# Transformer layer with a looked-up FFN: FFN columns laid out by chunk, moments of x on ScalarE, six products on GpSimd

## The chip, the cores and the metric

The kernel runs on one core of a Trainium2 chip. The metric is the time of one execution on the device in microseconds. Engines are called as in the profile: PE (matmuls), DVE (VectorE), ACT (ScalarE), POOL (GpSimd), SP (which here issues all DMAs).

## What is computed

The input x has 2048 tokens of 256 values. The reference, cut to what matters:

```python
LN(x) = (x - mean) / sqrt(var + 1e-5)
def attn(x):                        # 16 heads of 16, 64 latent keys
    Q = x @ Wq.T + bq;  V = x @ Wv.T + bv
    logits = einsum('bhtd,lhd->bhtl', Q, latent) / 4
    top, at = top_k(logits, 4)
    weighted = sum(softmax(top) * latent[at])
    return (weighted + V) @ Wo.T + bo
def ffn(x):                         # weights lut[idx], 16 values, 688 hidden columns
    h = silu(x @ gate.T) * (x @ up.T)
    return h @ down.T
x = x + LN(attn(LN(x)))
x = x + LN(ffn(LN(x)))
```

## The kernel before

**Tiling.** Eight groups g of 256 tokens, each of two tiles t of 128 tokens. Matrices are split in a high and a low fp32r part (hi, lo), and a product is three matmuls, hi x hi, hi x lo, lo x hi (`split3`). The high part is a copy of PSUM by ACT. In groups 0 to 4 PE then takes the high part off in PSUM (`take_off`: x_rest, q_rest, attn_rest, weights_rest) and ACT copies the rest; later DVE subtracts.

**One group.** POOL normalises x (norm_x), PE turns it (turn_x), ACT and PE make hi and lo, q(g), logits(g, t) into PSUM LP[t], ACT copies them to lg[t]. DVE finds the eight largest of each head (top; four pads are larger than all, so m8[4:8] are the top four), POOL subtracts the largest (shift_top into e4, shift into pr), ACT takes exps, POOL scales them by the reciprocal sum, DVE writes a mark over the top four in a copy of lg (mark, MATCH_REPLACE8) and multiplies: `pr = (marked == MARK) * pr` (probs). PE turns pr (turn_probs), ACT copies it (probs_turned), PE weighs the latents on top of v(g) in bank X (weigh), attn_out(g), squares and a power on POOL give the norm, DVE adds (add_attn). Then the FFN: turn_residual, six chunks f of gate_up(g, f) into GU[f % 2], tanh on ACT, gate and hidden on DVE, hhi on ACT (h_hi), hlo on POOL (h_lo), down(g, f) adding up in Y, squares_down, add_down, store. Chunk 5 has 48 hidden columns, the others 128.

**Looking up the FFN weights.** All weights stand side by side in `WALL` = 4352 columns, cut in nine pieces of 512 (the last 256). For each piece SP loads the indices (3 slots), ACT converts them (convert), DVE makes four one-hots (one_hot(i, s)), PE multiplies twelve times for each (look_up(i, s), banks GU[0] and GU[1] in turn), ACT writes fhi and flo (ffn_weights_hi, _lo). Gate and up lie by row chunk c first, so gate_up(0, 0) waits for all nine pieces (`s_flo, NP`). The down columns are centred: DVE sums them (centre_down), as it does for wo (centre_wo).

**Order.** Each engine runs a list of calls written out by hand or by a planner; every call waits on counting semaphores. PE's list mixes look-ups with the attention of groups 0 to 3 and starts gate_up(0, 0) after weights_rest(8). The moments of x are DVE's (moments_x, bn_stats), in four loads of 1, 1, 2 and 4 groups; POOL makes the power (rstds_x). DVE also makes the low parts of wq, the latent blocks and wv.

Of the kernel before, what the change touches and what calls it, by code (L numbers as in the profile page):

```python
# [13 lines left out]
P = 128  # L14
T = 2048
D = 256
# [23 lines left out]
MARK = -3.0e38  # L40
BO_LO = 32
PW = 512
PIECES = [(a, min(PW, WALL - a)) for a in range(0, WALL, PW)]
NP = len(PIECES)
FIRST_DOWN = KC * GUW // PW
# [6 lines left out]
LOADS = [(0, 1), (1, 1), (2, 2), (4, 4)]  # L52


def build(nc, x_d, wq_d, bq_d, wv_d, bv_d, wo_d, bo_d, lb_d, lw_d, lut_d, idx_d, out_d):
    ctx = ExitStack()
    with ctx:
# [47 lines left out]
        EPS_OF = {"a": EPS, "r": EPS, "d": 4 * EPS}  # L105
# [4 lines left out]
        ss = {k: sb(f"ss_{k}", [P, G * NT]) for k in EPS_OF}  # L110
        ve = {k: sb(f"ve_{k}", [P, G * NT]) for k in "xard"}
        rstd = {k: sb(f"rstd_{k}", [P, G * NT]) for k in "xard"}
        sum_o = sb("sum_o", [P, KC + 1])
        nm_o = sb("nm_o", [P, KC + 1])
        sum_d = sb("sum_d", [P, NC])
# [11 lines left out]
        e4 = [sb(f"e4_{t}", [P, H, K_TOP]) for t in range(NT)]  # L127
# [35 lines left out]
        s_wlo = sem("weights_lo_made")  # L163
        s_sum = sem("output_sums_found")
        s_cen = sem("output_means_found")
# [14 lines left out]
        s_mv = sem("moments_x")  # L180
        s_ss = {k: sem(f"squares_summed_{k}") for k in EPS_OF}
# [44 lines left out]

        N_WQ, N_LB, N_WV, N_WO, N_BO = 1, 2, 3, 4, 5
# [10 lines left out]
        def down_blocks(i):  # L238

            a, w = PIECES[i]  # L240
            cut = min(max(KC * GUW - a, 0), w)
            return cut, [((a + lo - KC * GUW) // D, lo) for lo in range(cut, w, D)]

        def bank_of(i):

            return GU[i % 2][:, :, :].rearrange("p u n -> p (u n)")
# [47 lines left out]
        def _(pe):  # L294
# [32 lines left out]
            def q(g):  # L327
                pe.wait_ge(s_xTlo, g + 1)
                if g == 0:
                    pe.wait_ge(s_wlo, N_WQ)  # L330
# [14 lines left out]
            def logits(g, t):  # L345
                if t == 0:
                    pe.wait_ge(s_qlo, g + 1)
                    if g == 0:
                        pe.wait_ge(s_wlo, N_LB)
# [19 lines left out]
            def v(g):  # L369
                if g:  # L370
                    pe.wait_ge(s_rTlo, g)
                else:
                    pe.wait_ge(s_wlo, N_WV)
# [19 lines left out]
            def attn_out(g):  # L393
                pe.wait_ge(s_alo, g + 1)
                if g == 0:
                    pe.wait_ge(s_one, 1)
                    pe.wait_ge(s_wlo, N_BO)
# [11 lines left out]
            def gate_up(g, f):  # L409
                k = NC * g + f  # L410
                if f == 0:
                    pe.wait_ge(s_rTlo, g + 1)
                    if g == 0:
                        pe.wait_ge(s_flo, NP)
                after(pe, s_h, k - 1)
                for u in range(2 if f < FC else 1):
                    for c in range(KC):
                        at = c * GUW + (2 * f + u) * P
# [4 lines left out]
            def down(g, f):  # L423
                if f == 0:
                    after(pe, s_y, g)
                pe.wait_ge(s_hlo, NC * g + f + 1)
                if g == 0 and f == NC - 1:
                    pe.wait_ge(s_pad, 1)
                at = KC * GUW + f * D
                for t in range(NT):  # L430
                    last = split3(Y[:, t, :], [w[:, f, t * P:(t + 1) * P] for w in (hhi, hlo)],
                                  [w[:, at:at + D] for w in (fhi, flo)], f == 0 and t == 0, f == NC - 1)
                last.then_inc(s_dn, 1)

            def look_up(i, s):

                w = PIECES[i][1]
                if s == 0:
                    if i == 0:
                        pe.wait_ge(s_pick, 1)  # L440
                    after(pe, s_flo, i - 1)
# [8 lines left out]
            def weights_rest(i):  # L450
# [3 lines left out]
                if i + 1 == NP:  # L454
                    pe.wait_ge(s_pad, 1)
# [36 lines left out]
            attn_rest(0)
            weights_rest(2)
            attn_out(0)
            q(2)
            look_up(3, 0)
            q_rest(2)
            look_up(3, 1)
            look_up(3, 2)
            look_up(3, 3)  # L500
            look_up(4, 0)
            weights_rest(3)
            look_up(4, 1)
            logits(2, 0)
            look_up(4, 2)
            logits(2, 1)
            turn_probs(1, 0)
            look_up(4, 3)
            turn_residual(0)
            look_up(5, 0)  # L510
            look_up(5, 1)
            turn_x(3)
            weights_rest(4)
            look_up(5, 2)
            v(1)
            look_up(5, 3)
            look_up(6, 0)
            turn_probs(1, 1)
            look_up(6, 1)
            look_up(6, 2)  # L520
            weights_rest(5)
            look_up(6, 3)
            weigh(1)
            look_up(7, 0)
            look_up(7, 1)
            weights_rest(6)
            x_rest(3)
            look_up(7, 2)
            attn_rest(1)
            look_up(7, 3)  # L530
            q(3)
            attn_out(1)
            look_up(8, 0)
            q_rest(3)
            look_up(8, 1)
            look_up(8, 2)
            weights_rest(7)
            look_up(8, 3)
            logits(3, 0)
            logits(3, 1)  # L540
            weights_rest(8)
            gate_up(0, 0)
            gate_up(0, 1)
            gate_up(0, 2)
            turn_probs(2, 0)
            turn_residual(1)
            down(0, 0)
            turn_x(4)
            gate_up(0, 3)
            v(2)  # L550
            gate_up(0, 4)
            down(0, 1)
            gate_up(0, 5)
            down(0, 2)
            down(0, 3)
            turn_probs(2, 1)
            gate_up(1, 0)
            weigh(2)
            gate_up(1, 1)
            attn_rest(2)  # L560
            gate_up(1, 2)
            x_rest(4)
            attn_out(2)
# [1389 lines left out]
```

## Time and profile before

| | us |
|---|---|
| median of 3 runs | 260.11 (260.0 to 260.18) |
| profiled execution | 259.64 |
| its span, first to last instruction | 257.9 |
| busy: PE / DVE / ACT / POOL | 223.5 / 213.5 / 167.3 / 157.3 |
| granted TensorE clock, mean | 0.978 |

The span leaves out 1.7 us around it. Busy PE time is that of pipelined matmuls, whose durations overlap.

### The profile page before, as it was taken

How to read it: one execution, taken by the hardware profiler on the slowest of the kernel's cores; microseconds unless marked ns; L12 is line 12 of the kernel's file. 1: busy time of each engine (PE TensorE's matmuls, PEld its weight loads, DVE VectorE, ACT ScalarE, POOL GpSimd, SP SyncE). 2: the span in 40 equal slices, each digit the busy share in tenths (PEclk: the TensorE clock that was granted, in tenths of full speed). 3: DMA queues.
4: the chain of work that ended last, by engine and by line, in shares of the span. 5: the costliest groups of instructions: out<-in, count | busy, mean ns of one | idle time of the engine just before them, and what ended most of it. 6: DMA issues, size and time to landing. Idle time of an engine off the chain costs nothing.

```text
span 257.9 us, 6246 instructions
## 1 busy us (share of the span) xinstructions
PE 223.5 (87%) x2088; PEld 188.2 (73%) x2088; DVE 213.5 (83%) x1081; ACT 167.3 (65%) x370; POOL 157.3 (61%) x197
## 2 busy tenths in 40 slices
PE   0187674769999988999998999999999999999991
PEld 0144363435564777989887998998999899899991
DVE  5175999998998989999999999999999997246341
ACT  0539884598878777577957677687577567265431
POOL 5330367795610649887696369769938967246351
PEclk9999989599999999999999999999999999999998
DMA  6999999142200000000010100001001001001011
GB/s 165 249 224 276 277 209 224 32 108 56 84 5 3 0 3 1 0 3 5 0 41 4 41 3 0 4 0 44 3 0 43 1 3 41 3 0 44 0 41 41
DMA packets 8099, 14.69 MB, mean 57 GB/s; under 512 B 1282, under 2 KB 7044, under 8 KB 7044
## 3 DMA queue, kind: packets, MB, share of 16 engines
q1 hardware_dynamic: 8068, 14.30, 22.5%
q8 instruction: 16, 0.26, 0.4%
q14 instruction: 15, 0.12, 0.2%
HBM read 12.20 MB, written 2.10 MB: 55 GB/s over the span
## 4 chain that ended last, share of the span: by engine, by line
PE 61%; DVE 18%; ACT 8%; issue 5%; POOL 4%; DMA 2%; SPq 1%; POOLq 0%; DVEq 0%; ACTq 0%
PE GU L298 7%; PE GU L300 6%; PE GU L299 6%; PE GU L445 5%; DVE m L1183 5%; PE Y L298 4%; DVE marked L1193 4%; PE LP L356 4%; PE Y L299 3%; PE Y L300 3%; PE LP L365 3%; PE X L298 3%; PE X L300 3%; PE X L299 3%; DMA idx<-idx_in 2%
## 5 line engine op out<-in xcount | busy, mean ns | idle before, releaser
L298 PE MATMUL GU<-rThi,fhi 128*128 128x256 f32 x176 | 50.7, 288 | 0.8 <-ACT flo L710 0.7
L1193 DVE MATCH_REPLACE8 marked<-m,lg 128x64 f32<-128x64 f32 x256 | 50.4, 207 | 0.0
L299 PE MATMUL GU<-rTlo,fhi 128*128 128x256 f32 x176 | 49.5, 281 | 0.0
L300 PE MATMUL GU<-rThi,flo 128*128 128x256 f32 x176 | 49.4, 281 | 0.0
L1727 POOL TENSOR_TENSOR hlo<-gates,hhi 128x256 fp32r<-128x256 f32 (+1 forms) x48 | 36.3, 759 | 17.3 <-ACT hhi L700 17.0
L1720 POOL TENSOR_TENSOR pr<-pr,r 128x1024 f32<-128x1024 f32 x16 | 32.6, 2039 | 9.5 <-ACT pr L745 7.3
L1183 DVE MAX8 m<-lg 128x8 f32<-128x68 f32 x256 | 37.7, 214 | 0.5 <-ACT lg L740 0.4
L298 PEld LDWEIGHTS GU<-rThi,fhi 128*128 128x128 f32 x176 | 33.1, 188 | 2.0 <-issue 1.6
L1232 DVE TENSOR_SCALAR hot<-rep 128x2048 bf16<-128x2048 bf16 (+1 forms) x36 | 26.0, 730 | 9.9 <-ACT rep L812 9.9
L299 PEld LDWEIGHTS GU<-rTlo,fhi 128*128 128x128 f32 x176 | 33.1, 188 | 0.1
L300 PEld LDWEIGHTS GU<-rThi,flo 128*128 128x128 f32 x176 | 33.1, 188 | 0.0
L445 PE MATMUL GU<-hot,pick 128*32 128x512 bf16 (+1 forms) x432 | 28.5, 390 | 3.4 <-DVE hot L1232 3.3
L1706 POOL TENSOR_TENSOR pr<-lg,m 128x1024 f32<-128x1024 f32 x16 | 31.0, 1940 | 0.0
L700 ACT ACTIVATE hhi<-gates 128x256 fp32r<-128x256 f32 (+1 forms) x48 | 19.7, 415 | 15.5 <-DVE gates L1224 15.4
L1216 DVE SCALAR_TENSOR_TENSOR gates<-gates,GU 128x256 f32<-128x256 f32 (+1 forms) x48 | 19.8, 412 | 12.0 <-ACT gates L797 11.4
L797 ACT ACTIVATE gates<-GU 128x256 f32<-128x256 f32 (+1 forms) x48 | 18.2, 381 | 17.6 <-PE GU L300 17.3
L298 PE MATMUL Y<-fhi,hhi 128*128 128x256 f32 x96 | 28.8, 300 | 0.4 <-DVE idx L1152 0.3
L299 PE MATMUL Y<-flo,hhi 128*128 128x256 f32 x96 | 27.1, 282 | 0.0
L300 PE MATMUL Y<-fhi,hlo 128*128 128x256 f32 x96 | 26.9, 281 | 0.0
L1209 DVE SCALAR_TENSOR_TENSOR pr<-marked,pr 128x1024 f32<-128x1024 f32 x16 | 23.6, 1474 | 0.3
L445 PEld LDWEIGHTS GU<-hot,pick 128*32 128x32 bf16 x432 | 9.8, 98 | 15.5 <-issue 8.0
L1713 POOL TENSOR_TENSOR e<-m 128x64 f32<-128x64 f32 x16 | 6.3, 396 | 24.1 <-DVE m L1183 24.0
(131 smaller groups left out, 628.7 us busy)
## 6 DMA issues: line engine op xcount, KB each, us to landing
idx<-idx_in SPq DMA_DIRECT2D x32, 256.0 KB, 10.7
out<-idx SPq DMA_DIRECT2D x8, 256.0 KB, 2.1
x<-x_in SPq DMA_DIRECT2D x1, 1024.0 KB, 17.7
x<-x_in SPq DMA_DIRECT2D x2, 256.0 KB, 4.8
x<-x_in SPq DMA_DIRECT2D x1, 512.0 KB, 13.3
idx<-idx_in SPq DMA_DIRECT2D x4, 128.0 KB, 3.2
pT<-wq_in SPq DMA_DIRECT2D x1, 256.0 KB, 6.2
pT<-lb_in SPq DMA_DIRECT2D x1, 256.0 KB, 6.2
```

Of the source, the lines that this page charges most:

```text
L298: pe.matmul(out, lh, rh, start=first, stop=False, skip_group_check=True)
L299: pe.matmul(out, lh, rl, start=False, stop=False, skip_group_check=True)
L300: return pe.matmul(out, ll, rh, start=False, stop=last, skip_group_check=True)
L445: last = pe.matmul(bank_of(i)[b * RB:(b + 1) * RB, 0:w], pick[:, s, p, :], hot[:, s, b, 0:w], start=s == 0 and p == 0, stop=s == STEPS - 1 ...
L1183: last = dve.max(m8[t][:, h, :], lg[t][:, h, :])
L1193: last = dve.match_replace(marked[t][:, h, :], m8[t][:, h, :], lg[t][:, h, 0:L], MARK)
L1209: dve.scalar_tensor_tensor(pr[t][:, :, :], marked[t][:, :, :], MARK, pr[t][:, :, :], ALU.is_equal, ALU.mult).then_inc(s_pr[t], 1)
L1216: dve.scalar_tensor_tensor(ga[0:rows, f % 2, :], th[0:rows, f % 2, :], 1.0, GU[f % 2][0:rows, 0, :], ALU.add, ALU.mult).then_inc(s_ga, 1)
L1232: dve.tensor_scalar(hot[:, s, :, 0:w], rep[i % 2][:, :, 0:w], float(NB * s), None, ALU.is_equal)\
L1706: pool.tensor_tensor(pr[t][:, :, :], lg[t][:, :, 0:L], m8[t][:, :, K_TOP:K_TOP + 1].broadcast_to([P, H, L]), ALU.subtract)\
L1720: pool.tensor_tensor(pr[t][:, :, :], pr[t][:, :, :], r4[t][:, :].rearrange("p (h a) -> p h a", a=1).broadcast_to([P, H, L]), ALU.mult)\
L1727: pool.tensor_tensor(hlo[0:rows, f, :], h32[0:rows, f % 2, :], hhi[0:rows, f, :].bitcast(F32), ALU.subtract).then_inc(s_hlo, 1)
```

## The change

- Gate and up columns are laid out chunk f first. Pieces 0 to 4 are the five whole chunks, piece 5 (256 wide) is the tail chunk, 6 to 8 are down. gate_up(0, f) waits only for the pieces that it reads. Even pieces below 6 are built in GU[1], the others in Y, so GU[0] is free for gate_up; the order puts gate_up(0, 0) to (0, 5) among the look-ups. down(0, 0) waits for all pieces.
- Tail of down: its low rows go to partitions 64 and up of the fhi block, and hhi is copied a second time to there, so two matmuls per tile do for three.
- Moments of x for groups 1 to 7 on ACT, by group (mean_x, squares_x); centre_down and centre_wo on ACT; low parts of wq, blocks and wv on POOL. The table parts on DVE follow the moments of group 0, POOL normalises before it builds the stationaries, and ACT has one small instruction at the start (first_table).
- For both tiles of groups 0 to 2 (POOL_PICKS): shift subtracts in place in lg, mark works on shifted values and writes 1.0, POOL multiplies pr by marked (all other marks are negative or zero), and the copy of the turned probabilities uses Relu.
- The order of all four engines' lists is a new one. SP's list stays.

```diff
-PIECES = [(a, min(PW, WALL - a)) for a in range(0, WALL, PW)]
+PIECES = [(a, PW) for a in range(0, KC * FC * 2 * P, PW)] + [(KC * FC * 2 * P, KC * P)] \
+    + [(a, PW) for a in range(DOWN, WALL, PW)]
+POOL_PICKS = {(0, 0), (0, 1), (1, 0), (1, 1), (2, 0), (2, 1)}
...
 def bank_of(i):
-    return GU[i % 2][:, :, :].rearrange("p u n -> p (u n)")
+    return (GU[1][:, :, :] if own_bank(i) else Y[:, :, :]).rearrange("p u n -> p (u n)")
...
 def gate_up(g, f):
...
-        if g == 0:
-            pe.wait_ge(s_flo, NP)
+    if g == 0:
+        pe.wait_ge(s_flo, max(f, LAST_OWN if f % 2 else 0) + 1)
...
 def down(g, f):
...
+        if g == 0:
+            pe.wait_ge(s_flo, NP)
...
+        for t in range(NT):
+            for i, w in enumerate((hhi, hlo)):
+                last = pe.matmul(Y[:, t, :], w[:, f, t * P:(t + 1) * P], fhi[:, at:at + D],
+                                 start=False, stop=i == 1, skip_group_check=True)
...
+def first_table():
+    act.wait_ge(s_id, 2)
+    act.activation(sq["a"][:, 0, 0:1], ident[:, 0:1], ACT.Copy)
...
 def logits(g, t):
+    if by_pool(g - 1, t):
+        act.wait_ge(s_ex, NT * (g - 1) + t + 1)
...
+               ACT.Relu if by_pool(g, t) else ACT.Copy).then_inc(s_pTs, 1)
...
+def mean_x(g):
+    act.wait_ge(s_x[load_of(g)], 16)
+    after(act, s_ss["x"], g - 1)
+    for t in range(NT):
+        at = NT * g + t
+        last = act.activation(sq["x"][:, t, :], x[:, at, :], ACT.Copy, scale=-1.0 / D,
+                              accum_out=nm[:, at:at + 1])
+    last.then_inc(s_nm, 1)
+def squares_x(g):
+    act.wait_ge(s_nm, g)
+    squares("x", lambda t: x[:, NT * g + t, :], g, True)
...
 def h_hi(g, f):
+    if f == FC:
+        act.activation(hhi[TU:TU + rows, f, :], h32[0:rows, f % 2, :], ACT.Copy)
...
+def centre_down(i):
+    act.wait_ge(s_used, STEPS * (i + 1))
+    for f, lo in down_blocks(i):
+        act.activation(flo[:, a + lo:a + lo + D], bank_of(i)[:, lo:lo + D], ACT.Copy, scale=-1.0 / D,
+                       accum_out=nm_d[:, f:f + 1]).then_inc(s_cen, 1)
...
 def mark(g, t, k):
+    values, mark = (e4, KEEP) if by_pool(g, t) else (m8, MARK)
-        dve.wait_ge(s_top, NT * g + t + 1)
+        dve.wait_ge(s_sh if by_pool(g, t) else s_top, NT * g + t + 1)
...
+def probs(g, t):                                  # on gpsimd, groups 0 to 2
+    pool.wait_ge(s_sc, NT * g + t + 1)
+    pool.wait_ge(s_marked, NT * g + t + 1)
+    pool.tensor_tensor(pr[t][:, :, :], pr[t][:, :, :], marked[t][:, :, :], ALU.mult).then_inc(s_pr[t], 1)
+def wq_lo():
+    pool.wait_ge(s_whi, N_WQ)
+    low(wlo[:, 0, :, :], w32[:, 0, :, :], whi[:, 0, :, :], s_wlo["wq"])
```

The lists' new order, cut to what is spoken of:

```
PE:   ... weights_rest(3) look_up(4,1) attn_rest(0) x_rest(2) look_up(4,2) attn_out(0) q(2) look_up(4,3) ...
      ... look_up(6,3) weigh(1) gate_up(0,0) attn_rest(1) gate_up(0,1) weights_rest(6) ... gate_up(0,5)
      look_up(8,0) .. look_up(8,3) v(2) weigh(2) weights_rest(8) gate_up(1,0) ... down(0,0) ...
ACT:  first_table xT_hi(0) convert(0) xT_lo(0) wq_hi blocks_hi mean_x(1) squares_x(1) convert(1) q_hi(0)
      ffn_weights_hi(0) q_lo(0) ffn_weights_lo(0) convert(2) ... probs_turned(0,1) mean_x(5)
      ffn_weights_hi(3) squares_x(5) attn_hi(0) ...
POOL: rstds_x0 norm_x(0) stationaries wq_lo blocks_lo rstds(x,1) norm_x(1) wv_lo shift_top(0,0) shift(0,0)
      shift_top(0,1) shift(0,1) scale_exps(0,0) rstds(x,2) scale_exps(0,1) probs(0,0) norm_x(2) probs(0,1)
      rstds(x,3) shift_top(1,0) rstds(x,4) shift(1,0) norm_x(3) shift_top(1,1) rstds(x,5) scale_exps(1,0)
      shift(1,1) rstds(a,0) probs(1,0) scale_exps(1,1) rstds(r,0) probs(1,1) norm_residual(0) ...
```

## Rows read from the trace of the kernel before

**Rows 1.** The page: busy time by engine, and PE in 40 slices.
```profile
PE 223.5 (87%) x2088; PEld 188.2 (73%) x2088; DVE 213.5 (83%) x1081; ACT 167.3 (65%) x370; POOL 157.3 (61%) x197
...
PE   0187674769999988999998999999999999999991
```

**Rows 2.** Windows: stretch, us, busy of each engine (instructions), clock, DMA.
```profile
13.50:62.00 48.50, 35.36 (x324) 21.95 (x328) 42.31 (x213) 34.25 (x55) 27.27 (x23) 0.89 0.80 184
62.00:94.00 32.00, 31.07 (x412) 18.31 (x403) 29.76 (x133) 25.53 (x49) 11.70 (x12) 1.00 0.07 19
94.00:108.00 14.00, 13.25 (x108) 12.57 (x109) 13.53 (x85) 9.14 (x21) 13.06 (x15) 1.00 0.00 1
94.00:248.60 154.60, 152.16 (x1327) 143.65 (x1328) 134.82 (x709) 101.81 (x258) 110.51 (x139) 1.00 0.04 13
```

**Rows 3.** Timeline of PE: start, us, line, out<-in; 12 matmuls apart.
```profile
243.79 0.28 PE L298 MATMUL GU<-rThi,fhi 128*128 128x256 f32 x1
...
245.21 0.28 PE L298 MATMUL GU<-rThi,fhi 128*128 128x256 f32 x1
```

**Rows 4.** Timeline of POOL and PE at the end.
```profile
250.62 0.73 POOL L1727 TENSOR_TENSOR hlo<-gates,hhi 48x256 fp32r<-48x256 f32 x1 [1.20 <-ACT hhi L700]
...
251.45 0.34 PE L298 MATMUL Y<-fhi,hhi 128*128 128x256 f32 x1
```

**Rows 5.** Timeline of PE and ACT at the start.
```profile
9.20 1.09 PE L305 MATMUL LP<-ident,xn 128*128 128x128 f32 x4 [9.20 <-POOL xn L1688]
...
9.38 1.28 ACT L812 ACT_TABLE_LOAD   x1 [9.38 <-DMA idx<-idx_in]
10.67 2.00 ACT L812 ACTIVATE rep<-idx,nv 128x2048 bf16<-128x2048 int32 x1
```

**Rows 6.** Timeline of ACT, then groups by form (busy us, mean ns).
```profile
62.98 0.50 ACT L773 ACTIVATE squares_r<-x,nm 128x256 bf16<-128x256 f32 x1
63.38 0.19 ACT L773 ACTIVATION_READ_ACCUMULATOR squares_r<-x,nm 128x1 f32 x1
63.47 0.50 ACT L773 ACTIVATE squares_r<-x,nm 128x256 bf16<-128x256 f32 x1
...
66.80 1.03 ACT L740 ACTIVATE lg<-LP 128x1024 f32<-128x1024 f32 x1 [1.04 <-PE LP L356]
67.80 2.00 ACT L812 ACTIVATE rep<-idx,nv 128x2048 bf16<-128x2048 int32 x1
69.71 1.01 ACT L758 ACTIVATE pT<-LP 128x1024 f32<-128x1024 f32 x1
...
L773 ACT ACTIVATE squares_a<-X 128x256 bf16<-128x256 f32 x16 | 6.0, 382 | 4.3 <-PE X L300 4.2
```

**Rows 7.** Page, costliest groups: busy us, mean ns | idle before.
```profile
L1720 POOL TENSOR_TENSOR pr<-pr,r 128x1024 f32<-128x1024 f32 x16 | 32.6, 2039 | 9.5 <-ACT pr L745 7.3
...
L1706 POOL TENSOR_TENSOR pr<-lg,m 128x1024 f32<-128x1024 f32 x16 | 31.0, 1940 | 0.0
...
L1209 DVE SCALAR_TENSOR_TENSOR pr<-marked,pr 128x1024 f32<-128x1024 f32 x16 | 23.6, 1474 | 0.3
```

**Rows 8.** Timelines of ACT and PE at the replay's checkpoints.
```profile
21.67 0.84 ACT L716 ACTIVATE qlo<-LP,bqv 128x256 fp32r<-128x256 f32 x2
...
47.06 1.32 PE L365 MATMUL LP<-ident,pr 128*128 128x128 f32 x5 [1.93 <-DVE pr L1209]
...
56.97 0.39 PE L399 MATMUL X<-bo,ones 128*128 128x256 f32 x1 [0.45 <-ACT alo L716]
...
80.24 1.07 PE L385 MATMUL X<-pT,lw 128*32 128x256 f32 x16
...
92.85 0.38 PE L312 MATMUL GU<-fhi,neg 128*128 128x256 f32 x1
```

**Rows 9.** Page, one-hots; then their line alone (duration min/median/max).
```profile
L1232 DVE TENSOR_SCALAR hot<-rep 128x2048 bf16<-128x2048 bf16 (+1 forms) x36 | 26.0, 730 | 9.9 <-ACT rep L812 9.9
...
L1232 DVE TENSOR_SCALAR hot<-rep x36: 361/682/1884, 12.7 to 88.4; 128x2048 bf16<-128x2048 bf16 x32, 128x1024 bf16<-128x1024 bf16 x4
```

More of the change, by code:

```diff
@@ L524, in _ @@
+            attn_out(1)
+            q(3)
             look_up(7, 0)
             look_up(7, 1)
-            weights_rest(6)
-            x_rest(3)
+            q_rest(3)
             look_up(7, 2)
-            attn_rest(1)
+            gate_up(0, 2)
+            logits(3, 0)
             look_up(7, 3)
-            q(3)
-            attn_out(1)
+            logits(3, 1)
+            turn_probs(2, 0)
+            gate_up(0, 3)
+            turn_probs(2, 1)
+            turn_x(4)
+            gate_up(0, 4)
@@ L547, in _ @@
+            attn_rest(2)
+            x_rest(4)
+            gate_up(1, 1)
+            q(4)
+            attn_out(2)
             down(0, 0)
[L548 to L551, printed above, removed]
+            q_rest(4)
             down(0, 1)
-            gate_up(0, 5)
+            gate_up(1, 2)
             down(0, 2)
+            logits(4, 0)
             down(0, 3)
[L556 to L559, printed above, removed]
@@ L906, in _ @@
             ffn_weights_hi(5)
-            probs_turned(1, 1)
-            convert(8)
-            ffn_weights_lo(5)
+            probs_turned(1, 0)
+            ffn_weights_lo(5)
+            mean_x(6)
+            squares_x(6)
+            mean_x(7)
+            squares_x(7)
+            rT_hi(0)
+            top_exps(2, 0)
+            convert(8)
+            probs_turned(1, 1)
+            exps(2, 0)
+            top_exps(2, 1)
+            centre_down(6)
+            attn_hi(1)
+            xT_hi(3)
@@ L910, in _ @@
             ffn_weights_hi(6)
-            xT_hi(3)
-            attn_hi(1)
+            tanh(0, 0)
+            attn_lo(1)
+            tanh(0, 1)
             ffn_weights_lo(6)
             xT_lo(3)
-            top_exps(2, 0)
-            attn_lo(1)
-            exps(2, 0)
+            exps(2, 1)
+            squares_attn(1)
             q_hi(3)
+            h_hi(0, 0)
+            q_lo(3)
+            h_hi(0, 1)
+            tanh(0, 2)
+            logits(3, 0)
+            squares_residual(1)
@@ L931, in _ @@
[L931 to L943 removed]
+            h_hi(0, 3)
+            rT_hi(1)
+            tanh(0, 5)
+            top_exps(3, 0)
+            exps(3, 0)
+            centre_down(8)
+            top_exps(3, 1)
@@ L971, in _ @@
             probs_turned(3, 1)
+            exps(4, 0)
+            tanh(1, 3)
+            top_exps(4, 1)
             h_hi(1, 3)
+            tanh(1, 4)
+            attn_hi(3)
+            xT_hi(5)
             h_hi(1, 4)
-            exps(4, 0)
             tanh(1, 5)
+            attn_lo(3)
+            exps(4, 1)
+            tanh(2, 0)
+            squares_attn(3)
             h_hi(1, 5)
-            attn_hi(3)
-            top_exps(4, 1)
-            xT_hi(5)
-            tanh(2, 0)
-            attn_lo(3)
@@ L1021, in _ @@
-            logits(6, 1)
-            tanh(3, 3)
-            probs_turned(5, 0)
+            probs_turned(5, 1)
             rT_hi(4)
             top_exps(6, 0)
-            probs_turned(5, 1)
+            h_hi(3, 1)
+            tanh(3, 2)
+            exps(6, 0)
+            top_exps(6, 1)
+            tanh(3, 3)
+            h_hi(3, 2)
+            exps(6, 1)
             h_hi(3, 3)
-            exps(6, 0)
+            attn_hi(5)
+            xT_hi(7)
             tanh(3, 4)
-            top_exps(6, 1)
@@ L1057, in _ @@
-            top_exps(7, 1)
+            tanh(4, 5)
             h_hi(4, 4)
-            attn_hi(6)
-            exps(7, 1)
-            tanh(4, 5)
             squares_attn(6)
@@ L1449, in _ @@
-            top(3, 1, 1)
-            hidden(0, 5)
             top(3, 1, 2)
```

1111 lines of the change are left out of this document (549 added, 562 removed).

## Prediction, made before the changed kernel was run

> **What bounds the kernel now.** I read the page first, for shares and slices [rows 1]: PE is busy 87% of 257.9 us and from the ninth slice on at 9 or more in nearly every one; DVE follows with 83%. Then the stretches [rows 2], which are the core of the matter. From 62 to 94 us PE is busy 31.07 of 32.00, from 94 to 248.6 us 152.16 of 154.60. What is taken from another engine there gives nothing. From 13.5 to 62 us PE is busy only 35.36 of 48.50, and DVE 42.31: there PE waits for the attention of group 0 and for one-hots. So the change can gain in three ways: by reaching the full stretch with more PE work done, by issuing fewer matmuls in it, by closing its holes (0.93 + 2.44 us). The rate of a full PE is read from twelve matmuls of 256 columns in a row: 245.21 - 243.79 = 1.42, so 0.118 each [rows 3]; the 280 ns durations overlap.
>
> **Fewer matmuls.** The tail chunk of the down product has 48 rows. The change lays its low part beside the high one in one block, so two matmuls per tile take the place of three: 2 per group, 16 in all. Fourteen lie in the full stretch: 14 x 0.118 = 1.65 us. The last two lie in the tail: tanh of the last chunk, hhi, hlo until 250.62 + 0.73 = 251.35, then the last product at 251.45 [rows 4]. ACT has one copy more ahead of this hhi, the 0.4 of hhi itself less 0.1 of overlap; the last product then starts 0.3 later and is 0.24 shorter. Tail: +0.1. In the other groups the copy lies under a full PE; uncovered it would be 8 x 0.3.
>
> **The start.** Before, DVE makes the table's parts ahead of the moments of x, the turn starts at 9.20, ACT loads its table at 9.38 when the first indices land, and converts at 10.67 [rows 5]. After, the moments come first, Pool normalises before it builds the stationaries and has two memsets less, and the table load is put at 1.5 us, where ACT is idle. By hand: turned x at 8.4, its high part done at 9.0, the conversion at 9.4, 1.3 us earlier. Some of it is taken back on ACT, where the moments of group 1 stand before the second conversion.
>
> **What ACT gets.** Means and squares of x for groups 1 to 7: 28 passes with accumulator. The nearest row is squares_r, 0.50 plus a read of 0.19, but two of them start 63.47 - 62.98 = 0.49 apart [rows 6]: 28 x 0.49 = 13.7 us. Bounds: 0.37, squares_a by the same reckoning, gives 10.4; 0.69, no overlap, gives 19.3. Centring of the down pieces 6 x 0.37 and of wo 4 x 0.5: 4.2. Then I counted ACT's queue in the new order from its first conversion to the low part of piece 8, each from its by-form row less 0.1 of overlap (the conversion: 69.71 - 67.80 = 1.9) [rows 6]: 9 conversions 16.3; high and low parts of looked-up pieces 10.3; logits, exps, turned probabilities and small exps 7.4 + 6.7 + 5.5 + 1.3 = 20.9; splits of x, residual, q and attention 6.0 + 10.2; weights 3.1; squares 3.5; tanh and hhi 4.7; new work 17.9. Sum 92.9, so not before 10 + 92.9 = 102.9 us. DVE's same count is about 79 (36 one-hots 21, four groups of maxima 17.5, seven tiles of marks 22, the rest 18) and Pool's about 67 (each of seven tiles shift, scaling and small ones 4.2, six products, the rest 26): ACT becomes the bound of the first 105 us.
>
> **What DVE and Pool exchange.** DVE loses the moments of seven groups, three splits, the centring, and six products of mean 1.47 (8.8) [rows 7], some 26 us in all. Pool gains six products. The trace has none on Pool with two full inputs and this result; shift (1.94) and scaling (2.04 in the mean) are nearest. I take 1.94, 11.6 us; the ends are 1.2, DVE's lowest, and 2.9, half again: 4 us less or 6 more on Pool, whose 67 of 105 leave room for either. Three splits of 512 columns each: 1.1, halfway down from 1.94 for 1024, with 0.7 and 1.94 as ends; q(0) waits for the first of them until 13.7 and for its one-hots longer. Marks of the first three groups now wait for Pool's shift (s_sh) instead of s_top. Behind them in DVE's queue stand the marks' followers and one-hots; the look-ups stand behind those. Copies of the next logits wait also for the exps, which read the shifted lg.
>
> **Replay**, each queue in its new order, rows' durations, no time for a semaphore, against the rows of before [rows 8]:
> - low part of q(0): 19.5 against 21.67.
> - group 0: top done 27.8 and 29.9; shift(0,0) 30.1, so its marks, at 32.1, do not wait. ACT is never free from 16 on, and gives exps at 35.1 and 36.6; Pool scales until 39.9, products 41.9 and, after norm_x(2), 45.0. The second turn starts at 45.0 against 47.06.
> - attn_out(0): 56.4 against 56.97. It hardly moves, because ACT's queue puts two means, a conversion and piece 3 ahead of attn_hi(0). But PE has seven look-up steps of 0.76 (5.3 us) more behind it.
> - group 1: shift(1,0) waits for squares_x(4) through rstds in Pool's queue until 51.5, shift(1,1) until 59.3: this takes part of the 5.3 back through DVE's marks.
> - weigh(1): 77.2 against 80.24, with the half piece already spent (4 steps x 0.32 = 1.3): 1.7 net.
> - turn of piece 8's rest done: 104.7, ACT's last low part 108.3. Before, it ends at 92.85 + 0.38; the work now ahead of it is 66 matmuls of gate_up(0) and 12 of v(2) (9.2), turns and weigh(2) (3.8), plus holes 0.65 and 0.75 [rows 2, 8]: 93.2 + 13.0 + 1.4 = 107.6. Gain 2.9.
>
> The replay lets squares follow their mean at once; they wait for the accumulator's read, 0.19 [rows 6], some seven times: 1.4 off. I take 1.5. Gate_up(0) among the look-ups thus fills little by itself: PE was full there already. It matters only where look-ups wait for ACT.
>
> **Sum.** Against the profiled execution: 259.64 (span 257.9 and 1.7 around it) - 1.5 - 1.65 + 0.1 = 256.6. The median shown is 260.11, 0.47 above it: 257.0 us.
>
> **The Trainium skill against rows.** One-hots last 682 ns in the median and 1884 at most [rows 9], in two sizes. The skill, "SBUF — State Buffer", section Who interferes with whom, says that DVE instructions of a two-port mode and Pool's share a port pair, and that the second waits for the whole of the first; the long ones agree with that in kind. By the rows, all 36 lose 26.0 - (32 x 0.68 + 4 x 0.36) = 2.8 us [rows 9]; a Pool busier by a third makes it 3.7, on DVE, which has room. By the rule at its worst, each meets a Pool instruction of 1.94 and waits 1.2: 43 us. I go by the rows and keep the worst as a rival.
>
> **Rivals.**
> *ACT's queue is late* (other side). It has 92.9 us of work in 98, each wait pushes all behind it: look-up banks, tanh, attn_hi. For it: the count, and that a fixed order fits only if the durations behind it do. Against: in the replay ACT is the last of the engines at nearly every meeting, so the others wait for it and not it for them. Decisive point: over 4.5 us of waits beyond the replay's 5.4 eats 2.9 + 1.55. At twice the replay's: 260.1 + 5.4 - 4.45 = 261.1.
> *Only the matmuls count*: waits eat the early gain, 260.1 - 1.55 = 258.6. For it: PE is full from 62 on, and attn_out(0) does not move.
> *DVE's relief counts in full*: on its chain from 24.7 to 49.5 stand centring 2.4, a split 0.6, moments 2.1, products 2.4, with the start 1.3: 8.8, so 249.8. Against: ACT's queue.
> *Relu needs another table.* The trace shows one table load for Copy, Identity, Exp, Tanh and Square [rows 5], no Relu. Two loads of 1.28 for each of six: 15.4 us on the engine that bounds, about 272. The skill, "ScalarE: Activation LUTs", Table sets, says that relu stands in every set; by it this costs nothing.
> *The port pair* binds DVE: its 79 us before piece 8 may grow by 26 until they reach 105; beyond, up to 43 - 26 = 17 late, 274.
>
> **Chances.** The replay's case (253.5 to 258): 0.50. Only matmuls (258 to 259.6): 0.18. No change (within 0.2%, 0.5 us, which is about what can be told from none here): 0.06. ACT late: 0.17. DVE's relief in full: 0.06. Relu 0.02, port pair 0.01. Faster 0.74, same 0.06, slower 0.20. The range 253.5 to 261.0 leaves out 0.06 below and some 0.12 above.
>
> **What would show it.** In the profile after: ACT busy 185 to 200 us, near 9 or more in the slices from 16 to 100 us; DVE about 187, Pool about 172; PE about 220; one table load; first conversion of ACT at 9.4; attn_out(0) near 56 with piece 4 begun; piece 8's rest near 106; three lines of 80 matmuls of Y and one of 32, no longer 96 thrice; holes of PE after 106 of 3 us or less. Wrong if attn_out(0) comes later than 59 or PE has holes of several us between 60 and 106, or if a new order opens holes after 106, which I have not replayed.

## The result: 253.0 us, and the profile after

The changed kernel takes 253.01 us in the median of four runs (252.63 to 253.55), the kernel before 260.06 beside it (259.79 to 260.18): a ratio of 0.9732, 95% interval 0.9712 to 0.9752. That is 7.1 us less, where 3.1 were forecast, and just below the range's lower end of 253.5. Run again later, it gave 252.89 (0.9718, 0.9692 to 0.9745). The profiled execution took 253.55 with a span of 251.8, so 6.1 less than the profiled one of before.

The page after, the rows that answer to [rows 1], with the granted clock:

```profile
PE 223.7 (89%) x2072; PEld 189.5 (75%) x2072; DVE 203.1 (81%) x1024; ACT 185.9 (74%) x455; POOL 182.2 (72%) x215
...
PE   0399952989699999999999999999999999999991
...
ACT  2669899999999969797876866786587684465541
POOL 5280569999999979958897897599669965175451
PEclk9999977699959999999999999999999999999998
```

ACT and Pool now stand at 9 in the slices from 38 to 74 us. The windows, for [rows 2]:

```profile
13.50:62.00 48.50, 39.86 (x404) 24.51 (x396) 42.53 (x200) 44.76 (x101) 34.35 (x34) 0.89 0.88 196
62.00:94.00 32.00, 29.00 (x302) 21.00 (x303) 29.08 (x151) 28.47 (x69) 29.91 (x25) 0.89 0.01 2
94.00:108.00 14.00, 14.00 (x146) 11.48 (x147) 13.07 (x76) 12.45 (x34) 13.08 (x15) 1.00 0.01 3
108.00:240.00 132.00, 132.00 (x1168) 125.81 (x1168) 108.34 (x567) 90.79 (x235) 95.57 (x120) 1.00 0.04 14
```

The first stretch holds 4.5 us more of busy PE, the second 2.1 less, and from 94 to 240 us PE shows no hole. The second stretch also has another clock: granted 0.89 where it was 1.00 before. PE is busy 4.83 of 7.20 us up to 69.2, then the granted clock is 0.50, the lower level of 1.2 GHz, until 76.05:

```profile
62.00:69.20 7.20, 4.83 (x70) 3.22 (x70) 6.29 (x37) 7.20 (x13) 6.69 (x6) 1.00 0.01 2
69.25:76.05 6.80, 6.21 (x37) 4.33 (x41) 6.80 (x27) 6.64 (x22) 6.63 (x9) 0.50 0.00 0
```

When the same kernel was profiled again, the lower level ended at 73.3. That execution was 0.2 us behind at 69.4, and 0.8 ahead from 76 us on: 36 look-up matmuls and the wait behind them took 2.45 us (73.79 to 76.24) where the first execution took 3.06 for the matmuls alone (73.99 to 77.05).

The checkpoints on PE's timeline, for [rows 5, 8, 4]:

```profile
7.14 1.09 PE L328 MATMUL LP<-ident,xn 128*128 128x128 f32 x4 [7.14 <-POOL xn L1735]
...
43.49 1.97 PE L388 MATMUL LP<-ident,pr 128*128 128x128 f32 x8 [4.51 <-POOL pr L1770]
48.07 1.19 PE L388 MATMUL LP<-ident,pr 128*128 128x128 f32 x6
...
57.46 0.39 PE L422 MATMUL X<-bo,ones 128*128 128x256 f32 x1 [0.56 <-ACT alo L752]
79.32 1.07 PE L408 MATMUL X<-pT,lw 128*32 128x256 f32 x16
80.32 0.39 PE L321 MATMUL GU<-rThi,fhi 128*128 128x256 f32 x1
105.82 0.50 PE L335 MATMUL Y<-fhi,neg 128*128 128x512 f32 x1
...
242.22 0.29 PE L323 MATMUL GU<-rThi,flo 128*128 128x256 f32 x1
...
245.55 0.39 PE L464 MATMUL Y<-fhi,hhi 128*128 128x256 f32 x1 [0.21 <-POOL hlo L1782]
```

The start on ACT's timeline, for [rows 5]: one table load in the whole execution, so Relu brought none.

```profile
0.71 1.28 ACT L732 ACT_TABLE_LOAD   x1 [0.71 <-PEq L2033]
...
9.41 2.00 ACT L872 ACTIVATE rep<-idx,nv 128x2048 bf16<-128x2048 int32 x1 [0.55 <-DMA idx<-idx_in]
```

Costliest groups of the page, for [rows 7, 9]:

```profile
L1331 DVE TENSOR_SCALAR hot<-rep 128x2048 bf16<-128x2048 bf16 (+1 forms) x36 | 36.4, 1029 | 9.6 <-ACT rep L872 9.6
...
L1775 POOL TENSOR_TENSOR pr<-pr,r 128x1024 f32<-128x1024 f32 x16 | 31.7, 1983 | 5.5 <-ACT pr L786 5.4
...
L388 PE MATMUL LP<-ident,pr 128*128 128x128 f32 x128 | 19.0, 297 | 4.9 <-POOL pr L1770 4.5
```

One-hots last 1029 ns in the mean, 730 before: 10.4 us more on DVE, not the 0.9 that I had for a busier Pool. By my count DVE lost some 26 us of work; its busy time is only 10.4 lower, 213.5 to 203.1, where I had put 187. Pool is busy 182.2 us for the 172 forecast.

**Where the 6.1 us came from.** The cut is the last rest matmul of the look-ups, weights_rest(8), since behind it both kernels have the same work but for what was moved. Before, from there to the last gate/up matmul: 248.61 - 92.85 = 155.76; after, 242.34 - 105.82 = 136.52 (242.34 is the last start and one pitch of 0.12). The work moved ahead of the cut, counted on the new timeline by starts (gate_up(0) 8.4, v(2) 1.6, turned probabilities of group 2 1.7, turns 0.7, weigh(2) 1.0, rounded), is 13.5. Before the cut, the old kernel with that work and its two holes of 0.65 and 0.71 would stand at 92.85 + 13.5 + 1.36 = 107.7, and the new one is 1.9 earlier. Behind it: 155.76 - 13.5 - 1.36 - 136.52 = 4.4, of which 14 matmuls are 1.7 and the hole at 139.53 in the old kernel, 1.10 <-DVE xTlo, another 1.1. The split hangs on the 13.5: the 66 matmuls of gate_up(0) are 8.4 with short waits among them and 7.8 at 0.118 each. Distances between starts show about 1.0 more in short waits that overlapping durations hide; 0.5 has no row. The tail is 0.2 longer.

### The profile page after: what moved, and what is told of

It reads as the page before. It is cut to its first block, busy times and chain, and to the rows that moved or that the text cites. A ratio compares the mean times of both kernels' runs of the same rounds, so it can differ in the third digit from the quotient of the medians.

```text
span 251.8 us, 6276 instructions
## 1 busy us (share of the span) xinstructions
PE 223.7 (89%) x2072; PEld 189.5 (75%) x2072; DVE 203.1 (81%) x1024; ACT 185.9 (74%) x455; POOL 182.2 (72%) x215
## 4 chain that ended last, share of the span: by engine, by line
PE 68%; ACT 3%; DVE 1%; issue 0%; POOL 0%; POOLq 0%; DVEq 0%; ACTq 0%
PE GU L321 9%; PE GU L323 8%; PE GU L322 8%; PE LP L388 5%; PE Y L321 4%; PE Y L478 4%; PE LP L379 4%; PE Y L322 3%; PE Y L323 3%; PE X L321 3%; PE X L408 3%; PE X L322 3%; PE X L323 3%; PE Y L464 2%; PE X L328 2%; PE LP L328 1%
## 5 line engine op out<-in xcount | busy, mean ns | idle before, releaser
L1331 DVE TENSOR_SCALAR hot<-rep 128x2048 bf16<-128x2048 bf16 (+1 forms) x36 | 36.4, 1029 | 9.6 <-ACT rep L872 9.6
L1292 DVE MATCH_REPLACE8 marked<-m,lg 128x64 f32<-128x64 f32 x160 | 31.7, 214 | 0.0
L321 PE MATMUL Y<-fhi,hhi 128*128 128x256 f32 x80 | 23.5, 293 | 0.3 <-DVE idx L1249 0.3
L388 PE MATMUL LP<-ident,pr 128*128 128x128 f32 x128 | 19.0, 297 | 4.9 <-POOL pr L1770 4.5
L322 PE MATMUL Y<-flo,hhi 128*128 128x256 f32 x80 | 22.6, 282 | 0.0
L323 PE MATMUL Y<-fhi,hlo 128*128 128x256 f32 x80 | 22.5, 281 | 0.0
L388 PEld LDWEIGHTS LP<-ident,pr 128*128 128x128 f32 x128 | 16.0, 154 | 6.9 <-POOL pr L1770 5.8
L1323 DVE TENSOR_TENSOR gates<-gates,GU 128x256 f32<-128x256 f32 (+1 forms) x48 | 20.0, 416 | 0.8
L478 PE MATMUL Y<-hot,pick 128*32 128x512 bf16 (+1 forms) x288 | 19.5, 401 | 0.0
L1755 POOL TENSOR_TENSOR pr<-lg,m 128x1024 f32<-128x1024 f32 x10 | 19.4, 1942 | 0.0
```

What stands on the lines that cost most here:

```text
L321: pe.matmul(out, lh, rh, start=first, stop=False, skip_group_check=True)
L322: pe.matmul(out, lh, rl, start=False, stop=False, skip_group_check=True)
L323: return pe.matmul(out, ll, rh, start=False, stop=last, skip_group_check=True)
L388: last = pe.transpose(LP[t][:, j * P:(j + 1) * P], pr[t][:, 2 * j:2 * j + 2, :].rearrange("p h l -> p (h l)"), ident[:, :])
L478: last = pe.matmul(bank_of(i)[b * RB:(b + 1) * RB, 0:w], pick[:, s, p, :], hot[:, s, b, 0:w], start=s == 0 and p == 0, stop=s == STEPS - 1 ...
L1292: last = dve.match_replace(marked[t][:, h, :], values[t][:, h, :], lg[t][:, h, 0:L], mark)
```

## The experiments

Each is the changed kernel but for the edit, unless said otherwise. "Cut" is the start of weights_rest(8), "end" the end of the last gate/up matmul, both on PE's timeline; the changed kernel has 105.82 and 242.34 (105.00 and 241.47 when run again, so a cut is good to some 0.8). The ratios are to the kernel before.

### Which engine bounds the first 105 us

**ACT without the moments of x** of groups 1 to 7 (mean_x and squares_x do nothing; mean zero and a constant power stand in, so the output is not the layer's).

```diff
 def mean_x(g):
+    return
 def squares_x(g):
+    return
```

> The changed kernel without the means and squares of x on ACT for groups 1 to 7: constants stand in their place, so ACT has 13.7 us less before 75 us and the output is that of another norm. Nothing is given to another engine. The changed kernel takes 253.0. Theory ACT (its queue is the bound of the first 75 us, as the replay says): PE's holes before 75 us, some 11 us, close by more than half, 243 to 247. Theory DVE (DVE, with one-hots that wait for Pool, is the bound): 251 to 253. Theory Pool (the chain shift, scaling, product): 250 to 253.

252.36 us, 0.9708 (0.967 to 0.9747), cut 104.84. ACT is busy 12.4 us less and the kernel gains 0.6, no more than executions differ. ACT alone is not the bound.

**DVE without half of the marks** of groups 0 to 2 (half of the heads keep a mark of one everywhere).

```diff
-for h in range(4 * k, 4 * k + 4):
+for h in range(4 * k, 4 * k + (4 if k % 2 or not by_pool(g, t) else 0)):
```

> The changed kernel with half of the marks of groups 0 to 2 left out (8 of 16 heads in six tiles, 48 x 0.19 = 9.1 us of DVE before 90 us); the marks there are a constant one. Theory DVE: 246 to 249. Theory ACT: 251.5 to 253. Theory Pool: a little earlier products, 251 to 253.

252.18 us, 0.9693 (0.9667 to 0.9718), cut 104.64. DVE has 9.1 us of marks less, but its one-hots grew from 36.4 to 42.7 us:

```profile
L1331 DVE TENSOR_SCALAR hot<-rep 128x2048 bf16<-128x2048 bf16 (+1 forms) x36 | 42.7, 1206 | 8.4 <-ACT rep L872 8.3
```

**Pool with the product of one head** in place of sixteen (the rest is left unmasked).

```diff
-pool.tensor_tensor(pr[t][:, :, :], pr[t][:, :, :], marked[t][:, :, :], ALU.mult)
+pool.tensor_tensor(pr[t][:, 0:1, :], pr[t][:, 0:1, :], marked[t][:, 0:1, :], ALU.mult)
```

> The changed kernel with Pool's six products cut to one head of 16 (six times 1.98 becomes some 0.3: 10 us of Pool less); the other heads keep weights outside the top four. Theory Pool: 246 to 249. Theory ACT or DVE: 251 to 253; if one-hots wait for Pool's products, their mean of 1029 ns falls towards 900 and DVE gains a few us, of which theory DVE would see 1 to 3 in the time.

253.5 us, 0.9744 (0.9708 to 0.978), cut 105.42: nothing gained, with ACT busy 35.25 of the 36 us from 38 to 74. The sign that was looked for on DVE did come: one-hots fall from 1029 to 890 ns in the mean and DVE's busy time from 203.1 to 198.3, so Pool's products do lengthen them; it is worth nothing in the time while ACT is full.

**Both, ACT without moments and Pool with one head** (the two edits above together, with their outputs).

> Both leavings-out at once: no means and squares of x on ACT for groups 1 to 7, and Pool's six products cut to one head. Each alone moved the changed kernel by less than 1 us. Theory of two level bounds (ACT's queue, and Pool with DVE behind its port): together they give 4 to 8 us, 245 to 249. Theory of something else that bounds (loads of indices until 46 us, conversions, semaphores): 251.5 to 253.

249.16 us, 0.9575 (0.9549 to 0.9601), cut 101.38. The two alone give 0.6 and nothing (253.5 against 253.0), together 3.8, just under the 4 to 8 forecast. The windows from 38 to 94 us, without moments first, then with one head:

```profile
38.00:94.00 56.00, 46.63 (x485) 31.83 (x486) 54.80 (x285) 44.12 (x83) 54.34 (x48) 0.88 0.32 69
38.00:94.00 56.00, 46.49 (x480) 31.39 (x481) 49.23 (x283) 52.49 (x124) 39.63 (x47) 0.89 0.30 65
```

With ACT light, DVE (54.80) and Pool (54.34) are full; with Pool light, ACT (52.49) is. So there are two bounds at nearly one height: ACT's queue, and DVE with Pool; who takes one down meets the other. Which of DVE and Pool binds with ACT light is not told apart: ACT light together with half of the marks was not run.

### What the moves of work bring

**Products back on DVE.** The calls of probs of groups 0 to 2 return to DVE's list, each one or two calls behind the tile's last mark; shift, marks and the copy of the turned probabilities take their old form again.

```diff
-POOL_PICKS = {(0, 0), (0, 1), (1, 0), (1, 1), (2, 0), (2, 1)}
+POOL_PICKS = set()
```

> One part of the change undone: the six products of groups 0 to 2 go back to DVE, with marks of the old value that wait for the maxima alone, unshifted logits and Copy. The rest, the new order too, stays; each product stands in DVE's list one or two calls behind the last mark. DVE has 7 to 9 us more, Pool 11.9 less. Theory DVE: 255 to 259. Theory ACT: 252.5 to 254. Theory Pool: 250 to 252. Mean of a one-hot falls below 950 ns if Pool's products lengthen them.

256.87 us, 0.987 (0.9841 to 0.9899), cut 109.56, 3.7 later.

**Moments back on DVE** of groups 1 to 7.

```diff
-mean_x(1)                # ACT, and so on to squares_x(7)
-squares_x(1)
+moments_x(1)             # DVE, and so on to moments_x(3)
```

> One part undone: the moments of x for groups 1 to 7 go back to DVE, by load, with one power on Pool for each load. ACT has 13.7 us less, DVE 8 to 9 more, Pool some 5 less. If DVE and Pool's port is as level a bound as ACT: 252.5 to 255. If ACT alone: 246 to 250. If DVE alone: 258 to 261.

257.56 us, 0.9879 (0.9845 to 0.9913), cut 110.56, 4.7 later: between the ranges of the theories, none of which had it.

**Both back on DVE**, the two edits above together: what is left of the change is the layout by chunk, the order, the start and the tail.

> The changed kernel with both moves of work undone: the x moments and the products of the first three groups are on DVE as before, so that the FFN layout by chunk, its order, the start and the two-matmul tail are what is left of the change. Theory A (the two moves are separate gains, both through DVE's part of the first 105 us): the losses of the two single undoings add up, 3.9 us for the products and 4.6 for the moments, so 253.0 + 8.5 = 261.5, a ratio near 1.005, and the last look-up's rest at about 114 us. Theory B (DVE is the bound once either move is undone, so that the second undoing is only partly paid again by ACT and Pool becoming free): 258.5 to 260. If the new order alone were worth the gain: 254 to 256.

256.74 us, 0.9872 (0.9838 to 0.9907), cut 109.96. That is below both theories, and nearest to the third range, 254 to 256: the second undoing costs nothing at all. Both moves together bring 3.8 us, and either alone none. Layout, order, start and tail by themselves bring 3.5 us against the kernel before (260.25 beside it), 1.9 by the profiled executions. In these all of it is won behind the cut: the cut lies 2.2 us behind the 107.7 of the old kernel with the moved work, and the stretch from cut to end is 136.52, as in the changed kernel. Busy time in the pages, first the version with both undone, then that with only the products undone, then that with only the moments undone:

```profile
PE 221.8 (87%) x2072; PEld 187.9 (73%) x2072; DVE 208.0 (81%) x1064; ACT 173.7 (68%) x399; POOL 166.0 (65%) x198
```

```profile
PE 224.1 (88%) x2072; PEld 189.6 (74%) x2072; DVE 206.8 (81%) x1030; ACT 186.0 (73%) x455; POOL 168.7 (66%) x209
```

```profile
PE 221.3 (86%) x2072; PEld 186.8 (73%) x2072; DVE 208.6 (81%) x1058; ACT 173.8 (68%) x399; POOL 179.7 (70%) x204
```

A single move takes instructions from DVE but hardly any busy time (208.0 to 206.8 or 208.6), above all because one-hots grow from 27.7 us to 31.5 or 35.5. From 38 to 94 us DVE is busy 55.19 of 56 us with both undone, 54.18 with the products undone and 54.37 with the moments undone, so it is full in all three. Only with both is DVE's busy time lower (203.1). Why the one-hots grow already when only moments leave DVE isn't told apart by these runs.

### The mask in place of eight replacements

**One comparison per tile on DVE** (is_ge with the fourth largest) in place of sixteen MATCH_REPLACE8, groups 0 to 2; all else as changed.

```diff
 def mark(g, t, k):
...
+if k == 0:
+    fifth = (e4 if by_pool(g, t) else m8)[t][:, :, 7:8].broadcast_to([P, H, L])
+    dve.tensor_tensor(marked[t][:, :, :], lg[t][:, :, 0:L], fifth, ALU.is_ge).then_inc(s_marked, 1)
+return
```

> The changed kernel with one is_ge mask on DVE in place of eight match_replace in the first three groups (about 13 us of DVE work less), moments on ACT and products on Pool as changed. Theory A (ACT's queue and the DVE/Pool pair are two bounds of nearly the same height in the first 105 us): ACT stays full, so 252 to 253, as when half of the marks was left out (252.2). Rival: DVE's work is the bound, and half or more of the 13 us comes off: 246 to 248.

256.34 us, 0.9851 (0.9819 to 0.9883), cut 108.42: DVE's work falls and the kernel is 3.4 us slower than the changed one. Both theories fell. The answer for the tile marked, and PE's longest wait:

```profile
L1298 DVE TENSOR_TENSOR marked<-lg,e x6: 1224/1242/3419, 35.3 to 87.5; 128x1024 f32<-128x1024 f32 x6
L1779 POOL TENSOR_TENSOR pr<-pr,marked x6: 2352/2474/2847, 42.5 to 94.0; 128x1024 f32<-128x1024 f32 x6
```

```profile
PE LP L392 <- POOL pr L1779: 6.6, 2, 6.4
```

The six comparisons take 11.2 us together (1866 ns in the mean), not the 7.4 of their median. DVE is busy only 44.2 of the 56 us from 38 to 94 (52.9 and 54.0 in the two executions of the changed kernel), Pool 54.5 (52.4 and 53.3), and the product for the second turn starts at 47.30 where it was 45.42. Rows of POOL, DVE and POOL again show how the 1.9 us begin:

```profile
36.88 1.90 POOL L1784 TENSOR_TENSOR pr<-pr,r 128x1024 f32<-128x1024 f32 x1 [2.74 <-DVE r L1312]
...
37.02 2.84 DVE L1298 TENSOR_TENSOR marked<-lg,e 128x1024 f32<-128x1024 f32 x1
...
38.87 1.04 POOL L1735 TENSOR_SCALAR ve_x<-ss_x 128x2 f32<-128x2 f32 x1
```

The scaling starts 0.6 later than in the changed kernel, since DVE's reciprocals stand behind a comparison; the next comparison starts inside the scaling and takes 2.84 us for 1.22; and Pool's small instruction behind it, 0.19 in the changed kernel, takes 1.04, until that comparison ends. The first product takes 2.80 for 2.35. So Pool ends later although DVE has less to do.

**The mask, and the moments on DVE** (the edits above together).

> The mask, and the x moments back on DVE (ACT has 15 us of passes less in the first 105 us), products on Pool. Theory A (ACT's queue and the DVE/Pool pair near one height): below the version with both back on DVE (251.6) if the pair has room, 249 to 251. Rival: the pair is the bound once ACT is free, and the products on Pool slow it through waits on the port: 252 or more.

256.42 us, 0.9856 (0.9795 to 0.9917), from four runs between 254.92 and 258.02: by its interval not told from the last one, and as the rival had it (252 or more). ACT is free there (7.60 of 12 us from 38 to 50), DVE and Pool are not (12.00 of 12 each).

**The mask, with moments and products on DVE.**

> A version that is meant to lighten both level bounds: in groups 0 to 2 one comparison on DVE of the logits with the fourth largest (one instruction of 128x1024, about 1.2 us) takes the place of 16 value loads and replacements (3.1 us), which pays for the moments of x and for the six products on DVE. Against the changed kernel ACT has 13.7 us less, POOL some 17 less, DVE 8 + 8.8 - 11.4 = 5 more, less what its one-hots wait less. Theory of two level bounds: 249 to 252. If DVE alone bounds then: 254 to 257.

251.55 us, 0.969 (0.9654 to 0.9727), cut 103.42, inside the first range. On top of the version with both back on DVE the mask brings 5.2 us by the medians, 4.7 by the ratios; on top of the changed kernel it costs 3.4. Pool's products are the difference. This is the fastest whole version of the study; against the changed kernel, 253.0, its interval overlaps, so that it is the better of the two is likely, not shown.

**The changed kernel once more.**

> The changed kernel unaltered, on the same chip as the three others, so that they can be set against it directly: ratio to the kernel before 0.971 to 0.975, time 252.6 to 253.6, the last look-up's rest at 105.8 and the last gate/up matmul's end at 242.3.

252.89 us, 0.9718 (0.9692 to 0.9745), cut 105.00 and end 241.47.

### Order, layout, start and tail

**Three matmuls for the tail chunk** again, with the low rows in flo and one copy of hhi.

```diff
-for i, w in enumerate((hhi, hlo)):
-    last = pe.matmul(Y[:, t, :], w[:, f, t * P:(t + 1) * P], fhi[:, at:at + D], ...)
+last = split3(Y[:, t, :], [w[:, f, t * P:(t + 1) * P] for w in (hhi, hlo)],
+              [w[:, at:at + D] for w in (fhi, flo)], False, True)
```

> One part of the changed kernel undone: the last down chunk is three matmuls per tile again, its low part stands in flo, and ACT's second copy of hhi is gone. Theory of the full PE: 14 x 0.118 = 1.65 us more, less 0.1 in the tail, against the changed kernel's 253.0: 254.5. If PE is not the bound behind 75 us: 253.0.

255.4 us, 0.9805 (0.9787 to 0.9824), cut 106.05. From cut to end 138.26 against 136.52: 1.74, as 14 x 0.118 = 1.65 had said. The medians differ by 2.4; the profiled executions by 1.8, which is this 1.74, 0.2 more at the cut and 0.2 less in the tail. The other 0.6 is the spread between executions.

**The start undone** on DVE, ACT and Pool.

```diff
 # ACT
-first_table()
-xT_hi(0)
 convert(0)
-xT_lo(0)
...
+xT_hi(0)
+xT_lo(0)
```

On DVE moments_x(0) stands one call later, on Pool stationaries before the norm.

> The start of the changed kernel undone: no early table load, ACT converts first, DVE makes the table's parts ahead of the moments of x, POOL the stationaries ahead of the first norm. Theory of loads (the second indices land at 16.7 whatever the start does, and ACT waits 1.86 us for them in the changed kernel): 253.0 to 253.5. Theory of the replay (1.3 us at the start is carried on by ACT's queue): 254 to 254.5.

254.65 us, 0.9808 (0.9775 to 0.9842), cut 106.74 and end 243.39. By the medians 1.6 us more; at the cut 0.9 or 1.7 later and at the end 1.0 or 1.9, against the changed kernel's two profiled executions. What the start gives is carried to the end.

**Group 0's FFN behind the look-ups**: gate_up(0, 0) to (0, 5), with their tanh, gates and hhi on the other engines, after weights_rest(8).

```diff
 weigh(1)
-gate_up(0, 0)
 attn_rest(1)
...
 weights_rest(8)
+gate_up(0, 0)
+gate_up(0, 1)
```

> The changed kernel with the group 0 calls of gate_up, tanh, gate, hidden, h_hi and h_lo moved behind the last look-up on every engine, between the calls of group 4's attention; the column layout and all else stays. It is what the layout by chunk permits, undone. Theory of the prediction (gate_up among the look-ups fills little, PE has other work): 253 to 255. Theory layout (it fills holes of PE that otherwise stay open before 75 us or opens new ones among the look-ups): 256 to 260.

262.43 us, 1.0091 (1.0057 to 1.0126): 9.4 us slower than the changed kernel, and beyond both theories. The cut comes at 102.40, only 3.4 earlier although 8.4 us of work left (2.6 earlier than in the second execution of the changed kernel). The other 5.0 are holes and short waits that this work had filled. From 76 us to the cut PE is busy 22.31 of 26.40 us; in the changed kernel, with that work, 29.80 of 29.80. The longest on PE's timeline:

```profile
80.61 0.50 PE L335 MATMUL X<-ahi,neg 128*128 128x512 f32 x1 [1.21 <-ACT ahi L752]
81.82 0.49 PE L335 MATMUL Y<-fhi,neg 128*128 128x512 f32 x1 [0.72 <-ACT fhi L892]
...
96.82 2.77 PE L478 MATMUL Y<-hot,pick 128*32 128x512 bf16 x48 [0.71 <-ACT flo L746]
```

Behind the cut, 147.92 stand against 136.52 + 8.4, so 3.0 more are lost there. The place that I gave the moved calls is mine, and part of the cost may be that order's.

**Kernel before, low part of x(5) ahead of probs(4, 0)** in DVE's list, which aims at the hole at 139.53.

```diff
+xT_lo(5)
 probs(4, 0)
-xT_lo(5)
```

> The kernel before with one call moved: on DVE, xT_lo(5) stands ahead of probs(4, 0) and sums(4, 1), not behind them. It is to show whether PE's largest hole of the second half (1.10 us at 139.5, ended by DVE's xTlo) reaches the end. Theory of the full PE: 1.0 to 1.2 us less than before, 258.9 to 259.1. Theory of other slack: the hole opens again further on, 260.0.

259.59 us against 260.28, 0.998 (0.9963 to 0.9997). From cut to end 155.12 instead of 155.76. The hole is gone, and 0.64 of its 1.10 with it.

**Kernel before, with the changed kernel's order behind weights_rest(8)** on every engine; PE's list as an example:

```diff
 turn_probs(2, 0)
+gate_up(0, 3)
+turn_probs(2, 1)
+turn_x(4)
+gate_up(0, 4)
 turn_residual(1)
...
-turn_x(4)
-gate_up(0, 3)
```

> The kernel before, edits and all, whose four lists run as they were up to the last weights_rest (on POOL up to rstds(a, 1)); behind that every call that is left comes in the order of the changed kernel. Only the order of the second half differs. Theory order (the changed kernel's second half has no holes and fewer short waits, which the prediction left out): 2 to 3 us less than before, 257.2 to 258.2, and PE takes some 2 us less from the last weights_rest to the last gate_up (155.8 before). Theory edits (the holes close because DVE and ACT come to the second half with less behind them): 259.5 to 260.3.

269.64 us, 1.0361 (1.033 to 1.0392). Both theories fell. The cut is at 93.11, as before; the loss is 10.2 us behind it. PE's timeline:

```profile
100.56 0.58 PE L298 MATMUL GU<-rThi,fhi 128*128 128x256 f32 x1 [3.34 <-DVE gates L1224]
...
104.97 1.94 PE L365 MATMUL LP<-ident,pr 128*128 128x128 f32 x8 [1.48 <-ACT lg L740]
...
115.77 0.39 PE L298 MATMUL X<-xThi,whi 128*128 128x256 f32 x1 [2.20 <-DVE rTlo L1116]
```

In that order DVE has marks and a product of 1.22 us between the gate calls of group 0, and the third gate_up has no bank until the first hidden call, at 100.09, is through. With 0.65 these are 7.7 us of holes, and after the first of them the matmuls stand 0.21 apart instead of 0.118 until 109 us: the granted clock of the stretch 94 to 118 is 0.76. The new order behind the cut did not pay without group 0's FFN done among the look-ups; order and layout go together here.

## Why the prediction was wrong

The direction and the size of the early gain held, the size in part by luck; of its mechanism half held; and the sum left a term out.

- **The failed step: no term for what lies behind 106 us.** The prediction named "closing its holes (0.93 + 2.44 us)" as the third way and then put nothing for those of the second half, "which I have not replayed". There the changed kernel gained 4.4 us, 1.7 by matmuls and about 2.6 by an order without holes: one of 1.1, about 1.0 in short waits, 0.5 that no row explains. The run with the moved low part shows that the one hole is worth 0.6 by itself. In every version with the new layout, order and two matmuls the stretch from cut to end is 136.5 to 136.7, whatever the first half does, with both moves undone and with the start undone too; where group 0's FFN came behind the look-ups it was 147.9. So the gain belongs to layout and order together. Which part of the order brings it is not shown: the run that was to show it opened other holes.
- **Early gain 1.5: right in size, partly by luck.** 1.9 in the first profiled execution, 2.7 in the second. Checkpoints: second turn 48.07 for 45.0, attn_out(0) 57.46 for 56.4, weigh(1) 79.32 for 77.2, the cut 105.8 for 104.7, to which the 1.4 taken off for accumulator reads is added. The replay ran 1 to 3 us ahead throughout, and not by those reads: a square starts 0.53 behind the last mean (13.23 to 13.76) where a mean takes 0.40, so seven such waits are 0.9. The 3.1 at the second turn are 1.2 before Pool's first product (41.08 for 39.9), 0.8 in two products of 2.35, 0.8 in norm_x(2), which took 2.04 for some 1.2, and 0.3 until PE starts. The replay also had no term for the clock, which fell once more at 69 us; the two executions of the same kernel show that 2.8 us more at the lower level go with 1.0 us. Its full price is not known.
- **Matmuls 1.65: right**, 1.74. **Tail +0.1: right**, +0.2.
- **"Gate_up(0) among the look-ups thus fills little by itself": wrong.** It fills 5.0 of its 8.4 us, some 5.8 by the second execution. The old PE was full from 62 on; the new one, with look-ups spread over a longer time, is not.
- **"ACT becomes the bound": half right.** ACT was full from 38 to 74, but without the moments only 0.6 us came. DVE with Pool stands at the same height; I had counted each alone, with 79 and 67 us of work in 105, and they were busy 89.1 and 81.0 us up to the cut.
- **Port pair: in kind right, mis-sized.** One-hots lost 10.4 us more, not 0.9. They were on DVE, whose relief of 26 us paid for it, so the kernel was not slower for it; it is a large part of why DVE's relief brought so little. Product on Pool: 2.37 in the median for the 1.94 I took, inside the ends.
- **Passes of ACT:** a mean and the next stand 0.40 apart (12.83 and 13.23), two squares 0.51; 0.46 in the mean for my 0.49. That size was right.
- **Rivals:** ACT late, slower than before: no. Only the matmuls, 258.6: no. DVE's relief in full, 249.8: no, and 9.1 us of marks less gave 0.8; the chance of 0.06 below 253.5 lay on this case alone, and the time came there by another way. Relu's table: no, one load of 1.28. The Trainium skill, "ScalarE: Activation LUTs", section Table sets, says that relu stands in every set; the trace agrees. The port pair late, 274: no.
- **A reading:** in [rows 1] PE stands at 9 from the tenth slice on, not from the ninth, which is a 6; nothing in the sum uses it.
- **Median against profile.** I added 0.5 because the profiled execution of before lay below its median; that of after lay 0.5 above. This is 1.0 of the 4.0 missed; 0.4 is the early gain, 2.6 the second half.

## What to carry to other kernels

An order written anew changes every stretch that it covers: read the holes and the short waits of all of them, also where PE is busy 98%, and give each a term, with both ends, before anything else. Work moved off one engine of DVE and Pool to the other, or off DVE altogether, must be counted for both together, since waits on each other take part of the relief; test two moves singly and together, for here each alone brought nothing and both 3.8 us. And work that can run early pays by what it fills later, when the look-ups thin out, which the profile of before doesn't show.

## What the runs showed of the hardware

The same 36 one-hots on DVE (32 of 128x2048 bf16, 4 of half the size) lasted in the mean 730 ns before, 785 in the new order with moments and products on DVE, 893 with the moments on ACT, 1003 with the products on Pool, 1029 in the changed kernel, 890 with Pool's products cut to one head, and 1206 with half of the marks left out. The median stayed between 682 and 708; a few long ones, up to 2.78 us, make the difference. A comparison of two fp32 inputs on DVE lasted 1.22 us at least, 1.24 in the median and 3.42 at most, and Pool's product 2.35 to 2.85. The Trainium skill, "SBUF — State Buffer", section Who interferes with whom, says that a DVE instruction with two SBUF inputs contends with one of GpSimd that reads SBUF, and that one in a two-port mode and Pool's exclude each other; the rows agree in kind: the comparison that began inside Pool's scaling ended 1.1 us after it, and Pool's small instruction ended with the comparison. What I had not expected is that taking work from DVE can lengthen what is left on it (48 marks less, one-hots 6.3 us longer), and that less work on DVE can make the kernel slower, as the mask did through Pool.
